# Maximum pass of an attention block on tiles of 64 queries of both heads of a pair

**Trace summary.** The page is one execution under the profiler, slowest core; times in us unless marked ns, Lnnn a source line. Parts: engine busy times, 40 slices in busy tenths (PEclk is TensorE's granted clock), DMA queues, the critical chain, the costliest instruction groups (busy, mean ns, idle before and its releaser), DMA issues.

```text
span 702.6 us, 12949 instructions
## 1 busy us (share of the span) xinstructions
PE 503.7 (72%) x3759; PEld 301.7 (43%) x3759; DVE 465.4 (66%) x1244; ACT 286.4 (41%) x510; POOL 385.8 (55%) x514
## 2 busy tenths in 40 slices
PE   1738869897998998999999988420024998897500
PEld 1213535554554554555555534210012677675400
DVE  6569646878779787788687721668774565451177
ACT  1430427565666664666666574110000332222122
POOL 4390136566385474664755446198007577777554
PEclk9988989999999999999999998755555999999955
DMA  7078722513416225144251010401001222222544
GB/s 214 0 180 218 207 69 47 154 22 77 131 24 141 72 47 155 21 92 129 43 141 39 3 38 1 136 15 7 0 0 43 68 77 84 80 85 76 160 120 120
DMA packets 68502, 58.63 MB, mean 83 GB/s; under 512 B 13824, under 2 KB 61824, under 8 KB 68160
## 3 DMA queue, kind: packets, MB, share of 16 engines
q1 hardware_dynamic: 65376, 51.42, 28.5%
q0 software_dynamic: 3072, 6.49, 3.1%
HBM read 31.89 MB, written 25.99 MB: 82 GB/s over the span
## 4 chain that ended last, share of the span: by engine, by line
PE 47%; DVE 17%; issue 11%; DMA 8%; SPq 8%; POOL 6%; ACT 2%; DVEq 1%; POOLq 0%; ACTq 0%
PE S L527 9%; PE S L481 7%; PE S L502 6%; PE S L726 4%; PE S L536 4%; PE S L717 4%; PE S L456 3%; PE S L483 3%; SPq L280 2%; DVE rope L1395 2%; SPq L369 2%; DMA den_scr<-Y 2%; POOL acc_scr L1083 1%; PE S L574 1%; DVE nmx L1205 1%
## 5 line engine op out<-in xcount | busy, mean ns | idle before, releaser
L1205 DVE TENSOR_REDUCE nmx<-S 128x1 f32<-128x512 f32 (+3 forms) x352 | 205.4, 631 | 70.2 <-PE S L483 67.8
L781 ACT ACTIVATE PT<-S 128x512 f32<-128x512 f32 x320 | 168.9, 599 | 68.5 <-PE S L502 68.3
L949 POOL TENSOR_SCALAR_AFFINE_SELECT PT<-PT 128x256 f32<-128x256 f32 x256 | 95.1, 410 | 128.2 <-ACT PT L781 128.2
L481 PE MATMUL S<-Kt,Qt 96*128 96x512 bf16 (+3 forms) x512 | 127.8, 309 | 24.5 <-DVE nmx L1205 13.5
L502 PE MATMUL S<-Qt,Kt 98*128 98x512 bf16 (+3 forms) x512 | 94.5, 303 | 15.6 <-issue 7.0
L483 PE MATMUL S<-causal,identb 128*128 128x128 bf16 x512 | 99.0, 224 | 0.0
L1075 POOL DMA_INDIRECT PT<-h_scr,Qt x48 | 50.9, 1061 | 57.8 <-issue 51.9
L527 PE MATMUL S<-PT,V 128*32 128x512 f32 (+3 forms) x1056 | 79.6, 443 | 2.1 <-POOL PT L949 2.1
L481 PEld LDWEIGHTS S<-Kt,Qt 96*128 96x128 bf16 x512 | 50.8, 99 | 69.1 <-DVE nmx L1205 28.6
L502 PEld LDWEIGHTS S<-Qt,Kt 98*128 98x128 bf16 x512 | 42.9, 99 | 52.4 <-issue 17.0
L1083 POOL DMA_INDIRECT acc_scr<-PT,Qt x48 | 48.7, 1015 | 19.4 <-issue 13.1
(11 more groups left out here) (192 smaller groups left out, 738.6 us busy)
## 6 DMA issues: line engine op xcount, KB each, us to landing
qk_scr<-parts SPq DMA_DIRECT2D x32, 192.0 KB, 2.8
Qt<-qk_scr SPq DMA_DIRECT2D x32, 192.0 KB, 3.2
Kt<-qk_scr SPq DMA_DIRECT2D x32, 192.0 KB, 3.5
qk_scr<-parts SPq DMA_DIRECT2D x32, 128.0 KB, 2.8
acc_scr<-RB SPq DMA_DIRECT2D x16, 256.0 KB, 3.6
V<-in_w SPq DMA_DIRECT2D x16, 256.0 KB, 3.3
h_scr<-h SPq DMA_DIRECT2D x9, 256.0 KB, 3.6
X<-in_x SPq DMA_DIRECT2D x8, 256.0 KB, 4.7
```

The lines of the kernel that those rows point to most:

```text
L481: pe.matmul(bank[:, e * w:e * w + w], Qt[0:TROWS, par, g % 2, g // 2, P * qt:P * qt + P], Kt[0:TROWS, par, g // 2, 0:w], start=True, stop= ...
L781: act.activation(o, bank if k < 2 else bank.rearrange("p (h n) -> p h n", h=2), ACT.Exp, scale=SCALE)\
L949: pool.affine_select(out=blocks, in_=blocks, compare_op=ALU.is_ge, fill=0.0, base=0, pattern=[[0, 2], [1, P]], channel_multiplier=-1).then ...
L1205: dve.tensor_reduce(nmx[:, hf, qt, o + 1 - heads:o + 1], S[:, EXP_BANKS + n % MAX_BANKS, 0:heads * w].rearrange("p (e n) -> p e n", e=head ...
```

**Old kernel.**

| | busy in the span | busy in 110 to 420 |
|---|---|---|
| time, median of the runs | 704.53 | |
| profiled execution | 704.37 | |
| its span | 702.6 | 310.0 |
| TensorE matmul | 503.7 | 290.53 |
| TensorE weight load | 301.7 | 166.15 |
| VectorE | 465.4 | 235.96 |
| ScalarE | 286.4 | 191.04 |
| GpSimd | 385.8 | 178.28 |
| granted TensorE clock | | 0.99 |

**Reference program.**

```python
B, T, D, H = 8, 512, 128, 16           # sizes that the inputs have; HD = 8
q, k, v = split(h @ Wq.T + bq), split(h @ Wk.T + bk), split(h @ Wv.T + bv)
q, k = apply_rope(q), apply_rope(k)
att = einsum('bhqd,bhkd->bhqk', q, k) / sqrt(HD)
att = where(tril(ones((T, T))), att, -inf)
y = einsum('bhqk,bhkd->bhqd', softmax(att), v)
x = x + ga * (y @ Wo.T + bo)           # then the expert stage
```

**Change tried.** A maximum job now takes tiles of 64 queries of both heads of a pair: tile t (0 to 7) is one matmul with 128 query columns as weights (64 of each head) against 64(t+1) keys. Up to four pairs of the same tile share a bank, and one matmul with a 64-row mask covers all of them. The number of jobs stays 44 a batch. The queries are stored so that query 64t+q of a block of 128 lies at place 2q+t, with the two heads of a pair next to each other; the sum of the rotary parts writes this order, and the copy of the result `Y` undoes it. The maxima are transposed in fp32 and split into their bf16 parts afterwards, the high part by ScalarE and the low one by VectorE. GpSimd's masks are issued once for four heads instead of twice for two.

```diff
+QH = P // 2
+MAX_STEPS = (((7, 0, 1), (5, 0, 1), (0, 0, 4)), ((7, 1, 1), (4, 0, 1), (4, 1, 1)), ((7, 2, 1), (4, 2, 1), (4, 3, 1)),
+             ((7, 3, 1), (6, 0, 1)), ((6, 1, 1), (5, 1, 1), (5, 2, 1)), ((3, 0, 2), (3, 2, 2)),
+             ((6, 2, 1), (5, 3, 1), (2, 0, 2)), ((1, 0, 4), (6, 3, 1), (2, 2, 2)))
+MAX_FIRST = (0, 3, 6, 9, 11, 14, 16, 19)
+NJ = 44
...
-        Qt = sb("Qt", [P, 2, 2, PAIRS, T], BF16)
+        Qt = sb("Qt", [P, 2, PAIRS, QT, 2, P], BF16)
...
-                    sp.dma_start(Qt[hh:TROWS:2, par, hh, js, :], src[0]).then_inc(s[f"fill{hf}"], 16)
+                    sp.dma_start(Qt[hh:TROWS:2, par, js, :, hh, :].rearrange("p j a q -> p (j a) q"), src[0].rearrange("s j (a q) -> s (j a) q", a=QT)).then_inc(s[f"fill{hf}"], 16)
...
-                    w = P * (qt + 1)
-                    for e, g in enumerate(heads):
-                        pe.matmul(bank[:, e * w:e * w + w], Qt[0:TROWS, par, g % 2, g // 2, P * qt:P * qt + P],
-                                  Kt[0:TROWS, par, g // 2, 0:w], start=True, stop=False)
-                        mm = pe.matmul(bank[:, e * w + w - P:e * w + w], identb[:, :], causal[:, :], start=False, stop=True)
-                    mm.then_inc(s["job_ps"], 1)
+                    w = QH * (t + 1)
+                    for e in range(pairs):
+                        j = 4 * (h // 8) + first + e
+                        queries = Qt[0:TROWS, par, j, t // 2].rearrange("p h (q t) -> p t (h q)", t=2)[:, t % 2, :]
+                        pe.matmul(bank[:, e * w:e * w + w], queries, Kt[0:TROWS, par, j, 0:w], start=(e == 0), stop=False)
+                    ends = bank[:, 0:pairs * w].rearrange("p (e n) -> p e n", e=pairs)[:, :, w - QH:w]
+                    pe.matmul(ends, masks[:, 1:3, :].rearrange("p a q -> p (a q)"), masks[:, 0:1, :].to_broadcast([QH, pairs, QH]),
+                              start=False, stop=True).then_inc(s["job_ps"], 1)
...
             def turn_max(b, hf):
-                pe.wait_ge(s["msplit"], 4 * b + 2 * hf + 2)
+                pe.wait_ge(s["job_free"], NJ * b + NJ // 2 * (hf + 1) + MAX_BANKS)
                 misc = take_bank(MAX_BANK[hf], "mrow_sb", 2 * b + hf + 1)
-                rows = misc[0:16, 0:T // 2].bitcast(BF16)
-                for a in range(QT):
-                    mm = pe.transpose(rows[:, P * a:P * a + P], mpart[:, hf, a].rearrange("p m h -> p (m h)"), identb[:, :])
+                for t in range(2):
+                    mm = pe.transpose(misc[0:4 * QT, P * t:P * t + P], nmx[:, hf, t].rearrange("p j a -> p (j a)"), cf["ident"])
                 mm.then_inc(s["mT_ps"], 1)
...
-                act.activation(Y[:, par, g, :], MISC[PV_BANK[g]], ACT.Copy).then_inc(s["Y_sb"], 1)
+                act.activation(Y[:, par, g, :].rearrange("p (a t q) -> p a q t", a=QT, t=2),
+                               MISC[PV_BANK[g]].rearrange("p (a q t) -> p a q t", a=QT, t=2), ACT.Copy).then_inc(s["Y_sb"], 1)
...
-            def mask(b, j):
-
-                wait("score_free", NX * b + 5 * j + 6)
-                for hh in range(2):
-                    head = PT[:, j % 4, hh, :]
-                    for blocks in (head[:, 0:W013].rearrange("p (k n) -> p k n", k=2)[:, :, 0:P],
-                                   head[:, KT_COL[3]:KT_COL[2] + P].rearrange("p (k n) -> p k n", k=2)):
-                        pool.affine_select(out=blocks, in_=blocks, compare_op=ALU.is_ge, fill=0.0, base=0,
-                                           pattern=[[0, 2], [1, P]], channel_multiplier=-1).then_inc(s["masked"], 1)
+            def mask(b, g):
+
+                wait("score_free", NX * b + 10 * g + 11)
+                heads = PT[:, 2 * (g % 2):2 * (g % 2) + 2].rearrange("p j h n -> p (j h) n")
+                for kt in range(QT):
+                    block = heads[:, :, KT_COL[kt]:KT_COL[kt] + P].rearrange("p e (q t) -> p e t q", t=2)
+                    for t in range(2):
+                        pool.affine_select(out=block[:, :, t, :], in_=block[:, :, t, :], compare_op=ALU.is_ge, fill=0.0, base=QH * t,
+                                           pattern=[[0, 4], [1, QH]], channel_multiplier=-1).then_inc(s["masked"], 1)
...
-            def split_max(b, hf):
-
-                dve.wait_ge(s["job_free"], NJ * b + NJ // 2 * (hf + 1) + MAX_BANKS)
-                m = nmx[:, hf].rearrange("p q (j h) -> p q h j", h=2)
-                hi = mpart[:, hf, :, 0, :].rearrange("p q (h j) -> p q h j", h=2)
-                lo = mpart[:, hf, :, 1, :].rearrange("p q (h j) -> p q h j", h=2)
-                c = Chain("msplit", 4 * b + 2 * hf)
-                c.link(dve.tensor_copy(hi, m))
-                c.step(dve.tensor_tensor(lo, m, hi, ALU.subtract))
+            def low_max(b, hf):
+
+                dve.wait_ge(s["mhigh"], 2 * b + hf + 1)
+                high, low = [mrow[:, hf, m, :].rearrange("p (q t) -> p t q", t=2) for m in range(MROWS)]
+                dve.tensor_tensor(low, MISC[MAX_BANK[hf]][0:4 * QT, 0:2 * P].rearrange("p (t q) -> p t q", t=2), high, ALU.subtract)\
+                   .then_inc(s["mrow_sb"], 1)
...
-                    if t % 2 == 0 and t >= 2:
-                        mask(i, t // 2 - 1)
+                    if t % 4 == 0 and t >= 4:
+                        mask(i, t // 4 - 1)
...
                     if t == 15:
-                        mask(i, PAIRS - 1)
+                        mask(i, GROUPS - 1)
                         modulate(i)
```

More of the change, by code:

```diff
@@ L52 @@
 VALUE_STEPS = (7, 10, 14)
-JOBS4 = 11
-NJ = JOBS4 * H // 4
+QH = P // 2
[4 more added lines that the diff above has]
+NJ = 44
 CH = 256
@@ L106, in adaln_moe_block @@
         identb = sb("identb", [P, P], BF16)
-        causal = sb("causal", [P, P], BF16)
+        masks = sb("masks", [QH, 3, QH], BF16)
         sameb = sb("sameb", [P, P], BF16)
@@ L136, in adaln_moe_block @@
         parts = sb("parts", [P, 2, 3, T], BF16)
-        Qt = sb("Qt", [P, 2, 2, PAIRS, T], BF16)
+        Qt = sb("Qt", [P, 2, PAIRS, QT, 2, P], BF16)
+        qsum = sb("qsum", [P, T])
         Kt = sb("Kt", [P, 2, PAIRS, T], BF16)
         V = sb("V", [P, 2, QT * H, 32])
-        nmx = sb("nmx", [P, 2, QT, 8])
-        mpart = sb("mpart", [P, 2, QT, MROWS, 8], BF16)
-        mrow = sb("mrow", [2 * 8, T], BF16)
+        nmx = sb("nmx", [P, 2, 2, 4, QT])
+        mrow = sb("mrow", [4 * QT, 2, MROWS, 2 * P], BF16)
         PT = sb("PT", [P, 4, 2, PTW])
@@ L180, in adaln_moe_block @@
         ACC2 = PTf[:, 0:NB * T].rearrange("p (b n) -> p b n", b=NB)
-        Qf = Qt[:, 0].rearrange("p h j t -> p (h j t)").bitcast(F32)
+        Qf = Qt[:, 0].rearrange("p j a h q -> p (j a h q)").bitcast(F32)
         iota = Qf[:, 0:CAP]
@@ L188, in adaln_moe_block @@
         fnm = Qf[:, 1700:1700 + QT * NB]
-        Q1 = Qt[:, 1].rearrange("p h j t -> p (h j t)").bitcast(F32)
+        Q1 = Qt[:, 1].rearrange("p j a h q -> p (j a h q)").bitcast(F32)
         sgnR, magR, gbb = [Q1[:, NB * D * n:NB * D * (n + 1)].rearrange("p (b n) -> p b n", b=NB) for n in range(3)]
@@ L227, in adaln_moe_block @@
         qk_scr = nc.dram_tensor("qk_scr", [2, 2, 2, TERMS, 64, T], BF16).ap()
-        m_scr = nc.dram_tensor("m_scr", [2, MROWS, 2, 4, T], BF16).ap()
+        m_scr = nc.dram_tensor("m_scr", [2, MROWS, 4 * QT, 2 * P], BF16).ap()
         den_scr = nc.dram_tensor("den_scr", [4, GROUPS, T], F32).ap()
@@ L236, in adaln_moe_block @@
             statA rstdA xnA rsA_steps hT_ps hT_sb proj_ps rope_sb ropesum r1_sb part1 part2 parts_sb
-            parts_out fill0 fill1 v_ps v_sb job_ps job_free msplit mT_ps mrow_sb mrow_out m_in0 m_in1
+            parts_out fill0 fill1 v_ps v_sb job_ps job_free mT_ps mhigh mrow_sb mrow_out m_in0 m_in1
             score_ps score_free masked pv_ps Y_sb den_out den_in rden_sb rden_out rb_in yn_sb
@@ L262, in _ @@
             for tile, name in ((wq4[:, :, :], "wq4"), (bq4[:, :], "bq4"), (wv[:, :], "wvT"), (identb[:, :], "identb"),
-                               (causal[:, :], "causal"), (sameb[:, :], "sameb"), (boc[:, :], "bo"), (wr[:, :], "wr")):
+                               (masks[:, :, :], "causal"), (sameb[:, :], "sameb"), (boc[:, :], "bo"), (wr[:, :], "wr")):
                 sp.dma_start(tile, d[name]).then_inc(s["w_in"], 16)
@@ L300, in max_out @@
                     wait(f"m_in{hf}", 16 * b)
-                sp.dma_start(m_scr[hf].rearrange("m hh j t -> (m hh j) t"), mrow[:, :]).then_inc(s["mrow_out"], 16)
+                sp.dma_start(m_scr[hf].rearrange("m r c -> r m c"), mrow[:, hf]).then_inc(s["mrow_out"], 16)
             def max_rows(b, par, hf):
                 wait("mrow_out", 16 * (2 * b + hf + 1))
-                sp.dma_start(Qt[TROWS:TROWS + MROWS, par, :, 4 * hf:4 * hf + 4, :], m_scr[hf]).then_inc(s[f"m_in{hf}"], 16)
+                sp.dma_start(Qt[TROWS:TROWS + MROWS, par, 4 * hf:4 * hf + 4].rearrange("m j a h q -> m (j a) (h q)"), m_scr[hf]).then_inc(s[f"m_in{hf}"], 16)
             def den_in(sl, par):
@@ L467, in max_scores @@
```

(72 more changed lines are left out.)

**After the run.** New time over old: 1.0477, so slower.

| | median us | runs | ratio to before, 95% interval |
|---|---|---|---|
| kernel before | 704.22 | 4, 703.03 to 705.18 | |
| changed kernel | 736.23 | 4, 734.47 to 744.1 | 1.0477, 1.0399 to 1.0555 |

The change makes the kernel 4.8% slower. The profiled execution of the changed kernel is the longest of its four: 744.1 us, span 742.4 us.

What follows compares the result with a forecast made beforehand. The prediction took TensorE to set the pace in the attention loop. Its terms summed as 704.5 - 7.5 - 3 - 2 + 3 + 1.6 + 2 = 698.6, so it forecast 698.5 us, range 690 to 705.

Steps and rivals of the forecast that it cites:

- TensorE sets the pace in the loop: Attention loop, 110 to 420 us: TensorE is busiest, 290.5 of 310 us at clock 0.99, VectorE second with 236.0.
- 6,144 columns fewer a batch at 0.43 ns, 2.6 us: TensorE's maximum pass: 28,672 columns a batch become 22,528, saving 18.5 us over the seven batches inside the loop.
- A 64-wide matmul streams for 27 ns, too short to hide the next weight load: 25 ns at 38 places a batch: Maximum pass: exposed weight loads give back 7 us, leaving net 11.5 us, of which 7.5 us should survive.
- VectorE saves 25 us, worth 3 us to TensorE: Narrower reductions and a single split operation free job banks sooner, gaining TensorE 3 us, plus 2 us in the opening.
- Masks of GpSimd in eights delay the splits by 3 us: Loop: a head group's masks start 1.6 us later, delaying normalisation and the key and query splits, about 3 us in all.
- 1.6 us at the last batch: Last batch: the later GpSimd masks add 1.6 us on the path.
- The query fill grows and costs 2 us in the opening, where VectorE saves 2: Opening: fill pieces of 256 bytes instead of 1 KB add some 2 us; VectorE, which limits that pass, saves 2 us.
- The way to a slower kernel that was named: Bunched masks and slower fill hold ScalarE, then TensorE, over 2 us every batch, ending near 711 us; slower given 0.15.

**Why the prediction was wrong.**

The main cause of the outcome: the new mask matmul has 64 rows of weights, and it stands between matmuls of 96 or more. At each change between the two, TensorE doesn't load the next weights while the matmul ahead still streams; by the recorded starts, the load begins some 0.1 us after the last column and its matmul with it. That costs about 0.1 us on either side of the mask: from a 512-wide matmul to its mask 0.31 us for 0.22, from a 64-wide mask to the next matmul 0.13 us for the 0.03 that it takes with 128 rows. It is an estimated 0.19 us in each of 44 jobs a batch, 8.4 us a batch and some 59 us over seven batches. With nothing but the mask's operands padded with zero rows to 128, the kernel took 693.0 us instead of 736.2, and with 72 rows 696.3 us; the kernel before with its mask cut to 64 rows took 814.5 us instead of 704.2. The time between the first and the last scores went 361.8 (before), 392.5 (changed), 349.3 us (changed, 128 rows). The 43.2 us regained there are fewer than 59, as a faster TensorE waits for others again: its matmuls' waits for ScalarE, VectorE, GpSimd and transfers between 110 and 420 us are 23.5 us with 128 rows and 5.4 us with 64.

A second part is TensorE's granted clock, which fell with the 64 rows. In the profiled execution of the changed kernel it stood at the lower of its two levels from 60 to 88 us, where the kernel before had 0.94 and the one with 128 rows 0.78 (the clock stands third from the end of the row):

```profile
60.00:88.00 28.00, 26.81 (x97) 11.57 (x97) 18.53 (x35) 4.88 (x11) 0.00 (x0) 0.50 0.63 167
```

In the loop it was 0.96 for 0.99: there the output projection's 512-wide matmuls took 716 ns, 599 before and 603 with 128 rows. How much of the 43 us is the clock's, and why it fell, no run shows. The distances of 0.31 and 0.13 us are medians over the loop and don't rest on it.

The Trainium skill's page "TensorEngine Tiling (Array Packing)", section "Tiling Modes", lists row tiles of 128, 64 and 32, and under "Key Properties" says that changing the tiling mode drains the TensorE. The traces agree with both as far as they go: a load that waits and some 0.1 us lost at each change to or from 64 rows, nothing lost at 72. That the cost is this change of mode rests on that page of the Trainium skill; the runs show the rows at which it appears. The Trainium skill's page "TensorE: Matmul & The Clock Gate", section "Step-by-step: what each phase is for", says of the weight load that the row count doesn't matter for its timing. That holds of the load's own duration here (93 ns at 64 rows, 98 ns at 128), not of when it may start.

The steps of the prediction, in turn:

- **TensorE sets the pace in the loop.** Right, before and after (290.5 and 304.5 of 310 us).
- **6,144 columns fewer a batch at 0.43 ns, 2.6 us.** Count and price hold: a 512-wide matmul is followed by its mask after 0.22 us, which is 0.43 ns a column. With 128 mask rows the loop is 12.5 us shorter than before (349.3 for 361.8), the net of everything that the change does there; no run takes the columns apart from the rest.
- **A 64-wide matmul streams for 27 ns, too short to hide the next weight load: 25 ns at 38 places a batch.** This step failed. It looked for the cost of a weight load in the width of the stream, and put the mask's change from 128 to 64 rows at nothing. With 128 rows a 64-wide mask is followed by the next matmul after 0.03 us in the median, which is its 64 columns, so the 7 us weren't there; with 64 rows each of its two borders costs 0.1 us, some 59 us in all, eight times what was put. The kernel before held a hint that columns aren't all: behind its masks a value matmul (128 rows by 32 columns) or a transpose with 16 columns started after 0.15 us, the others after 0.06.
- **VectorE saves 25 us, worth 3 us to TensorE.** Its busy time fell by 20.6 us (465.4 to 444.8), and by 29.3 with 128 mask rows; a reduction fell by 44 ns where 50 were put, and the new subtraction took 425 ns where 400 were put. The 3 us don't show: TensorE's matmuls waited 5.9 us in the loop for reductions before, 1.2 in the changed kernel, in which VectorE waits for TensorE, and 9.1 with 128 rows.
- **Masks of GpSimd in eights delay the splits by 3 us.** ScalarE waited 4.8 us for these differences after, 9.0 before, and 14.1 with 128 mask rows, each over 310 us. So the wait grew only where TensorE is fast; no run shows that the bunched masks are behind it. GpSimd's masks took 423 ns for 410.
- **1.6 us at the last batch.** From the last scores to the end the kernel took 267.2 us before, 271.0 changed and 267.9 with 128 mask rows. At most 0.7 us shows without the 64 rows.
- **The query fill grows and costs 2 us in the opening, where VectorE saves 2.** It grew from 3.2 to 3.6 us in landing, though the packets of the whole kernel rose from 68,502 to 91,684. With 128 mask rows the first scores start at 73.1 us, before at 73.6: the two together come to little, as forecast, but neither is shown by itself. In the changed kernel they start at 78.9 us.
- **Not in the sum: the copy of `Y` that undoes the order**, 595 to 1071 ns, 16 us of ScalarE. With a plain copy on top of the 128-row mask the time went from 693.0 to 691.7 us, less than the runs spread.
- **The way to a slower kernel that was named**, ScalarE held up by masks and fill and so TensorE, isn't what happened: TensorE's matmuls waited 4.2 us for ScalarE in the loop, 5.0 before.

With the border cost taken out, the measured 693.0 us lies in the range of 690 to 705 that was given for the change as a whole. That speaks for the size of the remaining sum, not for each of its terms, of which only the columns' price and the lengths of single instructions were read off. The forecast of 698.5 was 5.5 us above it; the loads that were taken for exposed (7 us) are a likely part.

**What to carry to other kernels.**

A matmul's price is not its columns alone. Before a matmul with few rows is put between full ones, look at the rows and columns of its neighbours and, in the trace, at whether its weight load starts with the matmul ahead; here zero rows up to 72 or 128 removed the cost without any other change. Read a matmul's cost from the distance between starts, not from the mean duration, which was 381 ns in the changed kernel and 384 before for the same matmul while each job lost 0.2 us.

**What the runs showed of the hardware.**

- A change between matmuls of 64 rows and of 96 or more costs 0.1 us in each direction; between 64 and 64 rows, or between 72, 96, 98 and 128, nothing (0.03 to 0.04 us from a 64-wide mask to the next start). The next weight load starts with its own matmul at such a change, and otherwise with the matmul ahead.
- Columns of weights count too: behind a 64-wide mask of 128 rows, a value matmul with 32 columns of weights started after 0.13 us, where most others started after 0.03.
- ScalarE's copy of 128x512 fp32 from PSUM, read in order and written to places 64 elements apart, took 1071 ns instead of 595.
- The granted clock differed between runs with the mask's rows: 0.99 from 110 to 420 us with 128 rows in either kernel, 0.96 and 0.90 with 64 rows in the changed kernel and the old one, where TensorE was busy for over 97% of the stretch. In the opening, between 20 and 88 us, it was 0.69 in the changed kernel, 0.90 before and 0.77 with 128 rows. Its two levels are 1.2 and 2.4 GHz. What lowers it here was not isolated.
